# Full attention on float32r: two row tiles of 12-bit parts, maxima over 1024 keys at a time, exponentials kept in the bias tables

## The chip, the core and the metric

The kernel runs on one core of a Trainium2 chip. The metric is the time of one launch in microseconds (us) of device time. The engines are TensorE (PE in the profile, its weight loads PEld), VectorE (DVE), ScalarE (ACT), GpSimd (POOL) and SyncE (SP), which here only issues DMAs.

## What is computed

The input is one sequence of 2048 tokens with 128 features. It goes through eight residual blocks, each of which begins with a layer norm: a causal mean, a mixture of experts, full attention with 16 heads of 8 features, the same mixture of experts again, a two-head rotary attention, a second mixture of experts, a windowed attention with 16 heads, and that second mixture again. The change concerns the third block and one step of the fourth:

```
qkv = x @ W_qkv + b_qkv
q, k, v = jnp.split(qkv, 3, axis=2)          # each to (B, N, 16, 8), here (1, 2048, 16, 8)
energy = jnp.einsum('bqhe,bkhe->bqhk', q, k)
attn = jax.nn.softmax(energy, axis=-1) / sqrt(E)
out = jnp.einsum('bihv,bvhd->bihd', attn, v)
return out.reshape(B, N, E) @ W_out + b_out
```

Per head that is a 2048 by 2048 matrix of scores over 8 features, its row maxima, its exponentials, and their product with 8 columns of values (and one column of ones, which gives the sums).

## The kernel before

The host program is straight-line code for each engine, with semaphores between the engines. `network` (L1967) runs the blocks in turn. Full attention is `attention_narrow` (L2005) with `FullHead` (L929): `project_heads` (L828), `attend` (L1029), `project_out` (L1345).

`project_heads` computes q and k, splits each float32 value into three bfloat16 parts and stores them to DRAM (`parts_scratch`, L925). `attend` works head by head. For each head SP stacks the parts in SBUF (L1115, L1117) as 72 rows, so that one bfloat16 matmul sums the nine products of parts. A ring of three stacks (`RING`) lets the next heads be loaded early.

In the step of head t, four engines work on three things at once:

- Maxima of head t+1. `take_max` (L1168) makes one bank of 512 keys for 128 queries (L1175), 64 banks per head, in a ring of three PSUM banks; DVE reduces each bank to one column of `part_max` (L1282).
- Exponentials of head t. `scores` (L1180) makes the transposed scores, 128 keys by 512 queries, 64 banks per head, in another ring of three banks (L1188). Three added rows carry the negated maxima. ACT takes the exponential of each bank into `p` (L1268).
- Weighted sums of head t. `weigh` (L1195) multiplies the exponentials of 128 keys by the values, as four float32 matmuls that write the four 32-row quarters of one bank (L1201). There are 16 such groups per head, one after every four banks of exponentials.

The head's maxima are negated on DVE (L1298 to L1303), turned by PE (L1213), copied (L1309) and put into the stack by DMA (L1122). The sums are copied by ACT (L1260), turned by PE (L1220) and normalised by DVE (L1314, L1316). The 16 heads run as three written out, three rounds of a hardware loop over three heads (`steps`), and four written out.

PE issues in the order that `step` writes. These are the waits that couple PE to ACT and DVE, V and U being 64 and BANKS 3:

```
pe.wait_ge(exp_ready, t.j * V + (v + 1 - BANKS))      # scores: bank of exponential v-3 is free
pe.wait_ge(max_taken, t.j * U + (u + 1 - BANKS))      # take_max: bank of maximum u-3 is free
pe.wait_ge(exp_ready, t.j * V + head.exps_before(g))  # weigh: the four exponentials of the group
act.wait_ge(scores_ready, t.j * V + (v + 1))          # ACT: scores of bank v are made
```

After the block, `moe` (L1999) runs the experts with weights and bias tables that have lain in SBUF since the start of the program.

Of the kernel before, what the change touches and what calls it, by code (L numbers as in the profile page):

```python
# [14 lines left out]
F32 = mybir.dt.float32  # L15
# [913 lines left out]
class FullHead:  # L929

    MAX_UNITS = NT * (T // BANK)
    EXP_UNITS = NT * (T // BANK)
    PV_GROUPS = NT
    P_RING, P_COLS = 4, T
    MASKED = False

    LATE_AT, COPY_AT, TURN_AT, NEG_AT = 2, 3, 8, 58
    EARLY, MAX_OVER = 8, 53

    @staticmethod
    def max_unit(u):
        return u // 4, slice(u % 4 * BANK, (u % 4 + 1) * BANK), None

    @staticmethod
    def exp_unit(v):
        cols = slice(v % 4 * BANK, (v % 4 + 1) * BANK)  # L950
        return v // 4, cols, None, cols, v // 4 % 4

    @staticmethod
    def groups_after(v):
        return max((v - 2) // 4, 0)

    @staticmethod
    def exps_before(g):
        return 4 * g + 4

    @staticmethod
    def groups_before(v):
        return v // 4 - 3

    @staticmethod
    def group(g):
        return [(q, slice(0, BANK), g, g % 4, slice(q * BANK, (q + 1) * BANK), g == 0, g == NT - 1) for q in range(4)]

    @staticmethod
    def out_tiles(attn):  # L970
        return attn.rearrange("p (g c) d -> p c g d", c=4)


# [371 lines left out]
def project_out(nc, m, name, w):  # L1345
# [5 lines left out]
    with nc.Block() as block:  # L1351
# [22 lines left out]
        @block.vector  # L1374
        def _(dve):
            for b in range(NT // 4):
                dve.wait_ge(y_ready, b + 1)
                tiles = m.x[:, 4 * b:4 * b + 4, :]
                nc.vector.tensor_tensor(tiles, m.ps[:, 4 + b, :].rearrange("p (c d) -> p c d", d=D), tiles,
                                        ALU.add).then_inc(y_added, 1)  # L1380
                dve.wait_ge(y_added, b + 1)
                tile_statistics(nc, m, range(4 * b, 4 * b + 4))

# [432 lines left out]
def expert_weights(nc, m, A, layer, ctx, loads_before):  # L1816
# [29 lines left out]
    if layer == 0:  # L1846
# [4 lines left out]
                        (b3, everywhere(A["L0_ffn_b3"]))]  # L1851
    else:
# [53 lines left out]
def memory(nc, ctx):  # L1906
# [54 lines left out]
    m.parts_dram = nc.dram_tensor("parts_scratch", (2, 3, D, T), BF16, kind="Internal").ap()  # L1961
    m.xn_dram = nc.dram_tensor("xn_scratch", (T, D), F32, kind="Internal").ap()
# [4 lines left out]
def network(nc, A, out):  # L1967
    with ExitStack() as ctx:
        m = memory(nc, ctx)
        (narrow0, narrow1, wide), attention_transfers = attention_weights(nc, m, A)  # L1970
        with ExitStack() as layer0:
# [7 lines left out]
            with nc.cleanup_on_exit():  # L1979
                attention_narrow(nc, m, "full", narrow0, FullHead)  # L1980
            with nc.cleanup_on_exit():
                moe(nc, m, "moe0b", w)
# [57 lines left out]
```

## Time and profile before

| | us |
|---|---|
| three runs | 2401.84, 2408.39, 2412.22 (median 2408.39) |
| span of the profiled execution (the page gives no other time for it) | 2406.3 |
| PE busy, over the whole span | 1988.3 (83%) |
| DVE busy | 1464.2 (61%) |
| ACT busy | 1086.5 (45%) |
| POOL busy | 575.8 (24%) |
| mean granted TensorE clock | 0.892 of full |
| PE's max matmuls of full attention (L1175), 1024 | 405.7 busy |
| PE's score matmuls (L1188), 1024 | 387.2 busy |
| DVE's reductions of full attention (L1282), 1024 | 635.7 busy, 682 ns each |
| ACT's exponentials of full attention (L1268), 1024 | 539.3 busy, 601 ns each |

Busy time is time in which at least one instruction of the engine is under way. Instructions of one engine overlap: a duration is longer than the distance from one start to the next, and the distance is what limits a dense stretch. The stage of the change is found on the page in slices 5 to 18 of 40: full attention's first matmul starts at 298.9 us and the last exponential at 1105.5 us.

### The profile page before, as it was taken

How to read it: one execution, taken by the hardware profiler on the slowest of the kernel's cores; microseconds unless marked ns; L12 is line 12 of the kernel's file. 1: busy time of each engine (PE TensorE's matmuls, PEld its weight loads, DVE VectorE, ACT ScalarE, POOL GpSimd, SP SyncE). 2: the span in 40 equal slices, each digit the busy share in tenths (PEclk: the TensorE clock that was granted, in tenths of full speed). 3: DMA queues.
4: the chain of work that ended last, by engine and by line, in shares of the span. 5: the costliest groups of instructions: out<-in, count | busy, mean ns of one | idle time of the engine just before them, and what ended most of it. 6: DMA issues, size and time to landing. Idle time of an engine off the chain costs nothing. (4 is left out here: it accounts for less than half of the span.)

```text
span 2406.3 us, 41291 instructions
## 1 busy us (share of the span) xinstructions
PE 1988.3 (83%) x11510; PEld 973.6 (40%) x11511; DVE 1464.2 (61%) x3129; ACT 1086.5 (45%) x2059; POOL 575.8 (24%) x624
## 2 busy tenths in 40 slices
PE   3598399999999999996796499997794588888794
PEld 3354113233222232323454455545563255555562
DVE  4665488888788888853666654433443555554433
ACT  1233417777677677774233323333233344445332
POOL 1454100000000000000554246662473100000464
PEclk8799659999899999998798699998997688888997
DMA  7012200000000000000012000004012200000012
GB/s 240 22 36 51 80 16 11 11 15 18 12 11 12 19 13 11 11 1 18 25 36 60 1 1 1 1 1 141 22 46 54 83 32 35 36 31 19 22 44 73
DMA packets 62484, 82.73 MB, mean 34 GB/s; under 512 B 10211, under 2 KB 47715, under 8 KB 61795
## 3 DMA queue, kind: packets, MB, share of 16 engines
q1 hardware_dynamic: 52322, 60.07, 7.7%
q0 software_dynamic: 9984, 20.47, 3.3%
q8 instruction: 91, 1.49, 0.3%
q14 instruction: 87, 0.70, 0.1%
HBM read 58.28 MB, written 21.76 MB: 33 GB/s over the span
## 5 line engine op out<-in xcount | busy, mean ns | idle before, releaser
L1282 DVE TENSOR_REDUCE full_part_max<-ps 128x1 f32<-128x512 f32 x1024 | 635.7, 682 | 105.4 <-PE ps L1175 104.4
L1268 ACT ACTIVATE full_p<-ps 128x512 f32<-128x512 f32 x1024 | 539.3, 601 | 273.0 <-PE ps L1188 270.3
L1175 PE MATMUL ps<-full_ks,full_qs 72*128 72x512 bf16 x1024 | 405.7, 404 | 23.8 <-DMA full_ks<-ones_bf 23.8
L1188 PE MATMUL ps<-full_qs,full_ks 75*128 75x512 bf16 x1024 | 387.2, 388 | 9.9 <-issue 5.5
L1201 PE MATMUL ps<-full_p,full_vh 128*32 128x512 f32 x2048 | 277.8, 615 | 0.8 <-ACT full_p L1268 0.7
L1188 PEld LDWEIGHTS ps<-full_qs,full_ks 75*128 75x128 bf16 x1024 | 98.2, 98 | 318.8 <-ACT full_p L1268 234.7
L1268 ACT ACTIVATE window_p<-ps 128x384 f32<-128x384 f32 (+1 forms) x256 | 117.8, 480 | 171.5 <-PE ps L1166 167.8
L1282 DVE TENSOR_REDUCE window_top<-ps 128x1 f32<-128x384 f32 (+1 forms) x256 | 132.5, 538 | 75.0 <-PE ps L1166 74.2
L1175 PEld LDWEIGHTS ps<-full_ks,full_qs 72*128 72x128 bf16 x1024 | 101.3, 99 | 186.6 <-DVE full_part_max L1282 92.6
L1146 POOL COPY full_vh<-xn 128x128 f32 (+1 forms) x16 | 4.6, 295 | 683.5 <-PE ps L1201 683.5
L1640 POOL TENSOR_TENSOR wide_total<-wide_total,wide_p 128x512 f32<-128x512 f32 x112 | 143.1, 1278 | 72.0 <-ACT wide_p L1738 66.3
L1166 PE MATMUL ps<-far,ident_bf 128*128 128x256 bf16 (+1 forms) x512 | 151.4, 298 | 0.0
L1738 ACT ACTIVATE wide_p<-ps 128x512 f32<-128x512 f32 x128 | 76.6, 599 | 160.5 <-PE ps L1663 158.3
L208 PE MATMUL ps<-ident,xn 128*128 128x128 f32 x128 | 29.6, 420 | 144.0 <-DVE xn L183 144.0
L1750 DVE TENSOR_REDUCE wide_part_max<-ps 128x1 f32<-128x512 f32 x128 | 84.8, 688 | 101.1 <-PE ps L1651 101.1
L1175 PE MATMUL ps<-window_ks,window_qs 72*128 72x384 bf16 (+1 forms) x256 | 94.2, 369 | 58.7 <-DMA window_ks<-parts_scratch 33.7
L1188 PE MATMUL ps<-window_qs,window_ks 75*128 75x384 bf16 (+1 forms) x256 | 91.8, 361 | 0.6 <-DMA window_qs<-window_neg_row 0.4
L208 PEld LDWEIGHTS ps<-ident,xn 128*128 128x128 f32 x128 | 24.4, 210 | 147.2 <-DVE xn L183 145.0
L706 DVE TENSOR_TENSOR moe0a_experts_h<-ps,L_b 128x512 f32<-128x512 f32 x78 | 53.9, 691 | 39.5 <-PE ps L662 18.6
L706 DVE TENSOR_TENSOR moe0b_experts_h<-ps,L_b 128x512 f32<-128x512 f32 x78 | 53.9, 691 | 39.5 <-PE ps L662 18.4
L1201 PEld LDWEIGHTS ps<-full_p,full_vh 128*32 128x32 f32 x2048 | 40.5, 108 | 85.7 <-ACT full_p L1268 67.8
L1650 PE MATMUL ps<-wide_k_high,wide_q 128*128 128x512 f32 x128 | 68.6, 536 | 2.4 <-POOL wide_three L1629 2.4
(544 smaller groups left out, 3302.3 us busy)
## 6 DMA issues: line engine op xcount, KB each, us to landing
full_qs<-parts_scratch SPq DMA_DIRECT2D x48, 96.0 KB
full_ks<-parts_scratch SPq DMA_DIRECT2D x48, 96.0 KB
window_qs<-parts_scratch SPq DMA_DIRECT2D x48, 96.0 KB
window_ks<-parts_scratch SPq DMA_DIRECT2D x48, 96.0 KB
L_w<-in_L_ffn_W SPq DMA_DIRECT2D x2, 2048.0 KB, 11.4
L_b<-in_L_ffn_b SPq DMA_DIRECT2D x2, 2048.0 KB, 11.9
xn_scratch<-xn SPq DMA_DIRECT2D x16, 256.0 KB, 2.6
parts_scratch<-full_in_parts SPq DMA_DIRECT2D x6, 512.0 KB, 3.7
```

The costliest lines, as they stand in the source:

```text
L208: last = nc.tensor.transpose(m.ps[:, i // 4, (i % 4) * P:(i % 4 + 1) * P], m.xn[:, i, :], m.ident[:])
L706: nc.vector.tensor_tensor(out[:, t.s % 2, :], ps, bias(e), ALU.add).then_inc(biased, 1)
L1166: return nc.tensor.matmul(sides, m.ident_bf[:], far, start=False, stop=True)
L1175: last = nc.tensor.matmul(bank, qs[t.s][0:ROWS, qt * P:(qt + 1) * P], ks[t.s][0:ROWS, keys], start=True, stop=not head.MASKED)
L1188: last = nc.tensor.matmul(bank, ks[t.s][:, kt * P:(kt + 1) * P], qs[t.s][:, queries], start=True, stop=not head.MASKED)
L1201: last = nc.tensor.matmul(m.ps[q * VC:(q + 1) * VC, OUT_BANK, cols], vh[:, t.s, kt, :], p[:, ring, p_cols], start=start, stop=stop)
L1268: nc.scalar.activation(p[:, ring, p_cols], exp_bank(t, v)[:, 0:queries.stop - queries.start], ACT.Exp, scale=w.scale).then_inc(exp_ready, 1)
L1282: nc.vector.tensor_reduce(to[:, u:u + 1], max_bank(t, u)[:, 0:keys.stop - keys.start], AX.X, ALU.max).then_inc(max_taken, 1)
L1640: nc.gpsimd.tensor_tensor(sums, before, p[:, g % P_RING, :], ALU.add).then_inc(summed, 1)
L1650: nc.tensor.matmul(bank, q, c.k_high[:, h, keys], start=True, stop=False)
L1738: nc.scalar.activation(p[:, g % P_RING, :], m.ps[:, g % BANKS, :], ACT.Exp, scale=w.scale).then_inc(exp_ready, 1)
L1750: nc.vector.tensor_reduce(part_max[:, u:u + 1], m.ps[:, BANKS + g % BANKS, :], AX.X, ALU.max).then_inc(max_taken, 1)
```

## The change

Full attention gets functions of its own, `attention_full`, `project_full` and `attend_full`; windowed attention keeps the old ones.

- Parts. q and k are split into two float32 parts each, the upper one with 12 bits cut off by a mask, and all four products are stacked: 4 x 8 = 32 rows, a row of zeros, and two rows for the negated maxima. The matmuls read them as float32r.
- Two row tiles. The keys are halved. The stack of keys 0 to 1023 lies in SBUF rows 0 to 34 and that of keys 1024 to 2047 in rows 64 to 98, each beside its own copy of the queries. Every max and every score is a pair of matmuls, one on each half of TensorE's rows, that write two different PSUM banks.
- Maxima. A pair fills two banks, and DVE reduces both in one instruction over 1024 keys: 32 per head where there were 64. The pairs go to two slots of two banks (banks 3 to 6) in turn. The turned maxima and the turned sums use the same slots, in the same order of turns.
- Exponentials. A "beat" is a pair of score matmuls and two exponentials, 32 beats per head, still in a ring of three PSUM banks. The exponentials lie in the two bias tables b1 and b2 of the experts, which are loaded from DRAM again (2 x 2048 KB) in the routing step of the second mixture.
- Weighted sums are the same 16 groups of four float32 matmuls.

The core of the diff:

```diff
+            def take_max(t, u, use, where):
+                i, b = u // 2, u % 2
+                if u == 0:
+                    pe.wait_ge(stacked[t.s], t.turn * 4 * 16)
+                if not (isinstance(use, int) and use < 2):
+                    pe.wait_ge(slot_taken, use - 1)
+                for g in range(2):
+                    rows = slice(g * GROUP, g * GROUP + ZERO + 1)
+                    last = nc.tensor.matmul(where[:, g, :], c.qs[t.s][rows, i * P:(i + 1) * P],
+                                            c.ks[t.s][rows, b * BANK:(b + 1) * BANK], start=True, stop=True)
+                last.then_inc(slot_filled, 1)
+
+            def scores(t, beat):
+                kp, qc = beat // 4, beat % 4
+                if beat == 0:
+                    pe.wait_ge(neg_rows, (t.j + 1) * 32)
+                if not (t.is_at(0) and beat == 0):
+                    pe.wait_ge(exp_ready, t.j * 2 * BEATS + (2 * beat - 1))
+                for g in range(2):
+                    rows = slice(g * GROUP, g * GROUP + ROWS_USED)
+                    bank = (t.c * 2 * BEATS + 2 * beat + g) % EXP_BANKS
+                    last = nc.tensor.matmul(m.ps[:, bank, :], c.ks[t.s][rows, kp * P:(kp + 1) * P],
+                                            c.qs[t.s][rows, qc * BANK:(qc + 1) * BANK], start=True, stop=True)
+                last.then_inc(scores_ready, 1)
...
+    def group_at(g):
+
+        return 6 if g == 0 else 5 + 2 * g
...
+            def step(t):
+                used, first = 0, first_use(t)
+                for beat in range(BEATS):
+                    scores(t, beat)
+                    for g in range(G):
+                        if not t.is_at(0) and group_at(g) == beat + BEATS:
+                            weigh(t.shifted(-1), g)
+                    while used < uses(t) and used < (beat + 1) * USES // BEATS - (OUT_AT if t.is_at(LAST) else 0):
+                        kind, head, u = use_of(t, used)
...
+                        used += 1
+                    for g in range(G):
+                        if group_at(g) == beat:
+                            weigh(t, g)
...
+                    act.wait_ge(scores_ready, t.j * BEATS + (beat + 1))
+                    if qc == 0 and not (t.is_at(0) and kp < 2):
+                        act.wait_ge(pv_done, t.j * G + (2 * kp - 2))
+                    for g in range(2):
+                        bank = (t.c * 2 * BEATS + 2 * beat + g) % EXP_BANKS
+                        nc.scalar.activation(p[kp % 2 * 2 + g][:, qc * BANK:(qc + 1) * BANK], m.ps[:, bank, :], ACT.Exp,
+                                             scale=w.scale).then_inc(exp_ready, 1)
...
+                for dst in (m.k_dram,) if X else (m.q_dram[:, 0], m.q_dram[:, 1]):
+                    sp.dma_start(dst[:, :, cols], parts[X][:, :, cols]).then_inc(parts_stored, 16)
...
-                attention_narrow(nc, m, "full", narrow0, FullHead)
+                attention_full(nc, m, "full", narrow0)
+            w.transfers = w.bias_transfers
+            w.loads += 16 * len(w.transfers)
             with nc.cleanup_on_exit():
-                moe(nc, m, "moe0b", w)
+                moe(nc, m, "moe0b", w, load=True)
```

What stands on PE in the middle of the second head. L1188 is a score matmul, L1175 a max matmul, L1201 the four matmuls of a weighted sum. Before:

```order
L1201 MATMUL ps<-full_p,full_vh 32x512 x4
L1188 MATMUL ps<-full_qs,full_ks 128x512
L1175 MATMUL ps<-full_ks,full_qs 128x512
L1188 MATMUL ps<-full_qs,full_ks 128x512
L1175 MATMUL ps<-full_ks,full_qs 128x512
L1188 MATMUL ps<-full_qs,full_ks 128x512
L1175 MATMUL ps<-full_ks,full_qs 128x512
L1188 MATMUL ps<-full_qs,full_ks 128x512
L1175 MATMUL ps<-full_ks,full_qs 128x512
L1201 MATMUL ps<-full_p,full_vh 32x512 x4
```

The same place in the changed kernel, where L1622 is a pair of scores, L1609 a pair of maxima and L1634 the weighted sum (its exponentials are now in L_b, the bias tables):

```order
L1634 MATMUL ps<-L_b,full_vh 32x512 x4
L1622 MATMUL ps<-full_qs,full_ks 128x512 x2
L1609 MATMUL ps<-full_ks,full_qs 128x512 x2
L1622 MATMUL ps<-full_qs,full_ks 128x512 x2
L1609 MATMUL ps<-full_ks,full_qs 128x512 x2
L1634 MATMUL ps<-L_b,full_vh 32x512 x4
```

Between two weighted sums there are still eight matmuls, but they stand as four pairs, and PE meets two waits for ACT instead of four. A weighted sum follows every second beat.

On DVE, one head's maxima from its first to its last, before (L1282 is the reduction of one bank, L1298 to L1303 the negation, L1309 the copy of the turned maxima, L1314 and L1316 the normalisation of the head before):

```order
L1309 COPY full_neg_row<-ps 48x128
L1282 TENSOR_REDUCE full_part_max<-ps 128x1 x16
L1314 RECIPROCAL full_recip<-ps 128x16
L1316 TENSOR_TENSOR tok<-ps,full_recip 128x4x4x8
L1282 TENSOR_REDUCE full_part_max<-ps 128x1 x48
L1298 TENSOR_REDUCE full_top<-full_part_max 128x16
```

and in the changed kernel, where L1715 reduces two banks at once, L1728 to L1732 negate and L1738 copies:

```order
L1738 COPY full_neg_row<-ps 32x128
L1715 TENSOR_REDUCE full_part_max<-ps 128x1 x15
L1743 RECIPROCAL full_recip<-ps 128x16
L1745 TENSOR_TENSOR tok<-ps,full_recip 128x4x4x8
L1715 TENSOR_REDUCE full_part_max<-ps 128x1 x15
L1728 TENSOR_REDUCE full_top<-full_part_max 128x16
L1729 TENSOR_SCALAR full_top<-full_top 128x16
L1730 TENSOR_SCALAR full_neg<-full_top 128x16
L1732 TENSOR_TENSOR full_neg<-full_top,full_neg 128x16
L1715 TENSOR_REDUCE full_part_max<-ps 128x1 x2
```

Two reductions of the following head now stand between the negation and the copy of its result, so that 32 reductions make a head.

## Rows read from the trace of the kernel before

**Rows 1.** Windows over the stage: us, busy of PE, PEld, DVE, ACT, POOL, clock, DMA, GB/s.
```profile
299.00:344.00 45.00, 42.63 (x75) 7.61 (x76) 43.46 (x77) 0.00 (x0) 0.00 (x0) 0.50 0.04 15
344.00:1107.00 763.00, 752.16 (x4099) 222.46 (x4097) 615.97 (x1074) 544.71 (x1039) 3.84 (x13) 0.98 0.04 12
```

**Rows 2.** Timeline of PE in the third head: start, us, engine, line, operation.
```profile
413.45 0.39 PE L1188 MATMUL ps<-full_qs,full_ks 75*128 75x512 bf16 x1
413.68 0.38 PE L1175 MATMUL ps<-full_ks,full_qs 72*128 72x512 bf16 x1
...
414.99 0.38 PE L1175 MATMUL ps<-full_ks,full_qs 72*128 72x512 bf16 x1
415.30 1.06 PE L1201 MATMUL ps<-full_p,full_vh 128*32 128x512 f32 x8
416.30 0.39 PE L1188 MATMUL ps<-full_qs,full_ks 75*128 75x512 bf16 x1
```

**Rows 3.** Timeline of ACT and DVE in the same stretch.
```profile
414.10 2.48 DVE L1282 TENSOR_REDUCE full_part_max<-ps 128x1 f32<-128x512 f32 x4 [0.36 <-PE ps L1175]
...
413.88 2.06 ACT L1268 ACTIVATE full_p<-ps 128x512 f32<-128x512 f32 x4 [0.78 <-PE ps L1188]
```

**Rows 4.** Starts of the copy of the turned maxima, one per head.
```profile
L1309 DVE COPY full_neg_row<-ps x1: 216/216/216, 391.4 to 391.4; 48x128 bf16<-48x128 bf16 x1
L1309 DVE COPY full_neg_row<-ps x1: 217/217/217, 438.1 to 438.1; 48x128 bf16<-48x128 bf16 x1
...
L1309 DVE COPY full_neg_row<-ps x1: 217/217/217, 578.9 to 578.9; 48x128 bf16<-48x128 bf16 x1
L1309 DVE COPY full_neg_row<-ps x1: 217/217/217, 625.9 to 625.9; 48x128 bf16<-48x128 bf16 x1
```

**Rows 5.** Timeline of the last head, which has no maxima beside it.
```profile
1086.28 2.06 ACT L1268 ACTIVATE full_p<-ps 128x512 f32<-128x512 f32 x4 [0.33 <-PE ps L1188]
1086.93 0.10 PEld L1188 LDWEIGHTS ps<-full_qs,full_ks 75*128 75x128 bf16 x1 [0.75 <-ACT full_p L1268]
...
1087.25 0.16 PEld L1201 LDWEIGHTS ps<-full_p,full_vh 128*32 128x32 f32 x8 [0.23 <-issue]
...
1088.68 2.06 ACT L1268 ACTIVATE full_p<-ps 128x512 f32<-128x512 f32 x4 [0.33 <-PE ps L1188]
```

**Rows 6.** Timeline of a head in the hardware loop.
```profile
600.93 0.39 PE L1188 MATMUL ps<-full_qs,full_ks 75*128 75x512 bf16 x1
...
601.46 2.06 ACT L1268 ACTIVATE full_p<-ps 128x512 f32<-128x512 f32 x4 [0.78 <-PE ps L1188]
```

**Rows 7.** Timeline of float32r matmuls in the two-head attention.
```profile
1451.73 0.50 PE L1661 MATMUL ps<-wide_q,wide_k_high 128*128 128x512 f32 x1
...
1452.07 0.40 PE L1662 MATMUL ps<-wide_q,wide_k_low 128*128 128x512 f32 x1
...
1453.01 0.40 PE L1661 MATMUL ps<-wide_q,wide_k_high 128*128 128x512 f32 x1
...
1453.24 0.39 PE L1662 MATMUL ps<-wide_q,wide_k_low 128*128 128x512 f32 x1
```

**Rows 8.** Timeline of the turned sums on PE, second head.
```profile
401.84 0.60 PE L1220 MATMUL ps<-ident,full_out 128*128 128x128 f32 x4
```

**Rows 9.** Timeline and window at the first max matmul of the stage.
```profile
287.07 0.91 SPq L1115 DMA_DIRECT2D full_qs<-parts_scratch  x1
...
298.94 1.46 PE L1175 MATMUL ps<-full_ks,full_qs 72*128 72x512 bf16 x3 [23.76 <-DMA full_ks<-ones_bf]
...
292.00:294.00 2.00, 0.00 (x0) 0.00 (x0) 0.00 (x0) 0.00 (x0) 0.00 (x0) 0.50 0.19 80
```

**Rows 10.** DMA issues of the page: the load of the bias tables, KB each, us to landing.
```profile
L_b<-in_L_ffn_b SPq DMA_DIRECT2D x2, 2048.0 KB, 11.9
```

**Rows 11.** The slow clock in the first head, and a window of the experts stage.
```profile
349.67 1.94 PE L1201 MATMUL ps<-full_p,full_vh 128*32 128x512 f32 x8
...
1220.00:1230.00 10.00, 8.49 (x41) 4.56 (x38) 5.30 (x11) 2.92 (x5) 4.48 (x7) 1.00 0.14 33
```

More of the change, by code:

```diff
@@ L926, in _ @@
             sp.wait_ge(parts_stored, 6 * 16)
[L929 to L971, printed above, removed]
 class WindowHead:
@@ L1382, in _, with set_fixed_rows @@
                 tile_statistics(nc, m, range(4 * b, 4 * b + 4))
+KEYS = T // 2
+GROUP = 2 * 32
+STACK = 4 * HD
+ZERO, NEG_ROWS = STACK, STACK + 1
+ROWS_USED = STACK + 3
+SPLIT_BITS = 0xFFFFF000
+def set_fixed_rows(nc, pool, c, r, link):
+    for g in range(2):
+        ones, zero = slice(g * GROUP + ZERO, (g + 1) * GROUP), slice(g * GROUP + ZERO, g * GROUP + ZERO + 1)
+        link(nc.gpsimd.memset(c.ks[r][ones, :].bitcast(F32), 1.0))
+        link(nc.gpsimd.memset(c.ks[r][zero, :].bitcast(F32), 0.0))
+        link(nc.gpsimd.memset(c.qs[r][zero, :].bitcast(F32), 0.0))
@@ new lines, in attention_full @@
+def attention_full(nc, m, name, w):
+    layernorm(nc, m, f"{name}_ln")
+    with ExitStack() as ctx:
+        c = Named()
+        c.ring = 3
+        c.qs = [ctx.enter_context(nc.sbuf_tensor(f"{name}_qs{r}", [P, T], F32R)) for r in range(c.ring)]
+        c.ks = [ctx.enter_context(nc.sbuf_tensor(f"{name}_ks{r}", [P, KEYS], F32R)) for r in range(c.ring)]
+        c.p = [b[:].rearrange("p (r e) f -> p r (e f)", r=2) for b in (m.b1, m.b2)]
+        project_full(nc, m, f"{name}_in", w, c)
+        attend_full(nc, m, name, w, c)
+    project_out(nc, m, f"{name}_out", w)
@@ L1851, in expert_weights @@
                         (b3, everywhere(A["L0_ffn_b3"]))]
+        w.bias_transfers = [(b1, everywhere(A["L0_ffn_b1"])), (b2, everywhere(A["L0_ffn_b2"]))]
     else:
@@ L1961, in memory @@
     m.parts_dram = nc.dram_tensor("parts_scratch", (2, 3, D, T), BF16, kind="Internal").ap()
+    m.q_dram = nc.dram_tensor("q_halves_scratch", (D, 2, 2, T), F32, kind="Internal").ap()
+    m.k_dram = nc.dram_tensor("k_halves_scratch", (D, 2, T), F32, kind="Internal").ap()
     m.xn_dram = nc.dram_tensor("xn_scratch", (T, D), F32, kind="Internal").ap()
```

313 lines of the change are left out of this document (added).

## The prediction

> **What bounds the kernel now.** I read the windows over the stage first. In the main part of full attention PE is busy 752 of 763 us at an almost full clock, DVE 616 and ACT 545 [rows 1]. Busy PE may still be waiting, so the next view is PE's timeline within one head. There four banks of scores and four of maxima start 0.22 us apart without a gap, the weighted sum starts 0.31 after the last of them, and the next score starts 1.00 after that; the whole repeats every 2.85 us (413.45 to 416.30) [rows 2]. ACT and DVE stand still for 0.78 and 0.36 us in each such cycle, both waiting for PE [rows 3]. So PE's streaming bounds the stage: 16 cycles of 2.85 are 45.6 us, and a head takes 46.7 us where it is written out and 47.0 in the hardware loop [rows 4]; the 1.1 to 1.4 us beyond are the turned sums and maxima.
>
> What the two other engines could do alone: ACT starts exponentials (2.06 - 0.60) / 3 = 0.49 us apart, so four take 1.95; DVE starts reductions (2.48 - 0.68) / 3 = 0.60 apart, so four take 2.40 (the 0.60 and 0.68 are the durations of a single one, as the table before gives them) [rows 3].
>
> **The change, step by step.** The obvious sum is this: eight matmuls of 0.22 become four pairs, 0.9 us of PE's cycle go, and DVE's 2.40 would be next, which gives 38 us a head and some 110 us in all. I do not believe it, since it leaves out the length of the way from ACT to PE and back. With three banks filled two at a time, `scores` of a beat must wait until the *first* exponential of the beat before is finished. One exponential alone then covers the making of the next pair. That loop must be summed.
>
> (1) From the start of an exponential to PE's next score that waits for it: 1086.28 to 1086.93, 0.65 us [rows 5].
>
> (2) From the start of that score to the exponential of its bank: 413.45 to 413.88, 0.43 us [rows 2, 3]. In the hardware loop the same step takes 0.53 (600.93 to 601.46) [rows 6]. I take that at its face for nine of the heads.
>
> (3) The matmuls are float32r now. After a wait, the next one starts 0.34 us later (1451.73 to 1452.07); in a dense run the distance is 0.23 [rows 7]. So the weight load of a float32r matmul that follows a wait is exposed by 0.11; the bfloat16 pair in rows 2 shows 0.23 against 0.22, about nothing. Step (2) is then 0.54.
>
> (4) A pair on two row tiles. No matmul of the old kernel stands on row tiles. The nearest row is the weighted sum, four matmuls on four column tiles: its eight weight loads are over in 0.16 us [rows 5], and its two passes over 512 columns for each tile are over in 1.00, where a single float32r matmul of 512 columns takes 0.23 [rows 2, 7]. Column tiles thus load and stream side by side. From below a pair costs what one matmul costs, 0.23; from above it costs two after each other, 0.46. I take 0.23, the nearer row. The Trainium skill, "TensorEngine Tiling (Array Packing)", section Key Properties, says that different tiles load weights and multiply in parallel; the rows above show it for column tiles, and none shows it for row tiles.
>
> (5) A beat without a weighted sum, "light", is ruled by the loop: 0.54 + 0.65 = 1.19 us. PE's own work in it is 0.11 + 2 x 0.23 = 0.57, and it idles for the rest.
>
> (6) A beat with a weighted sum, "heavy", is ruled by PE: exposed load 0.11, the scores 0.23, then from the maxima to the sum 0.31, then 1.00 until the next scores: 1.65 us. ACT needs only 1.19 and waits.
>
> (7) Light and heavy beats alternate, 16 of each: 1.19 + 1.65 = 2.84 us, against 2.85 now. The saving of PE's time goes into waiting. In the loop it is 2.94.
>
> (8) Per head on top: the four transposes of the turned sums (0.60) [rows 8] stand in a heavy beat in place of a pair (0.23), +0.4 with the start; two heavy beats carry a second pair of maxima, 2 x 0.23; ACT's copy of the sums stands in a light beat and delays it by about 0.1; the turned maxima stand in a light beat, in PE's idle time. Together 1.0 us.
>
> The Trainium skill, the same page and section, also says that a change of tiling mode drains TensorE. The entry to the weighted sum shows 0.31 - 0.22 = 0.09 us [rows 2], and that is in (6). By that rule the turned sums, which stood among full-array matmuls, now need two more changes, about 0.2 us a head and 3 us in all; the sum leaves it out.
>
> (9) DVE: the reduction over 1024 elements costs from 0.60 (no more than now) to 1.20 (two of now) from start to start; at 1.20, two are 2.40 of 2.84 us. It is not what ends last, and a slot is needed again only two pairs later. If that cover were gone, DVE's rate would set 2.40 a cycle, less than is there anyway.
>
> Heads 0 to 14: six written out take 16 x 2.84 + 1.0 = 46.4 against 46.7, which saves 1.8 in all; nine in the loop take 16 x 2.94 + 1.0 = 48.0 against 47.0, which costs 9.0. The last head has no maxima: now 2.40 a cycle (1086.28 to 1088.68, bound by PE and ACT) [rows 5], then 0.11 + 0.31 + 1.00 + 1.19 = 2.61, so 16 x 0.21 = +3.4. After the last exponential two weighted sums are left instead of one, +1.0.
>
> (10) Before the loop. The first head's maxima take DVE 64 x 0.60 = 38.4 us of the 45 [rows 1]; 32 x 1.20 is the same, and from below half. PE is far from the bound there. Two more reductions stand before the copy of the negated maxima. I take 0, with -6 as the lower end. The projection stores 6 MB instead of 3, but each piece as soon as it is split; the first stack is 768 KB instead of 612, at 80 GB/s 9.6 us instead of 7.6, in the 11.9 us between 287.07 and 298.94 [rows 9]. I take 0, from -5 to +5.
>
> (11) The bias tables are loaded again, two transfers of 2048 KB, 11.9 us to landing [rows 10], issued where routing begins. The layer norm's stores are ahead of them and the whole routing beside them; the first addition of a bias comes in the experts stage. Cost 0; uncovered it would be 12. SP's queue carries six issues a head instead of seven; the row of negated maxima is due six beats before the next head begins, about 8 us for a transfer that issues in less than 1 us [rows 9]. Cost 0.
>
> Sum: -1.8 + 9.0 + 3.4 + 1.0 = +11.6 us on the span of 2406.3, so 2417.9. The median of the runs is 2.1 above that span, which gives 2420.0.
>
> **Rivals.** *Weight loads of the two row tiles go one after the other.* Then the second matmul of a pair is 0.11 later: +0.11 in a light beat, +0.10 in a heavy one, 16 x 0.21 = 3.4 us a head, 54 for 16 heads: 2474. For it: no row shows row tiles, and a load of 128 columns exposes 0.11 where the column tiles load only 32 each. Against it: eight loads in 0.16 [rows 5]. The point from which it decides is whether the second load of a pair starts with the first or after it.
>
> *The row tiles do not stream side by side either.* A pair takes 0.46: +0.46 in a heavy beat, +0.23 in a light one, 11 us a head, 177 in all: 2597. For it only that no row excludes it.
>
> *The clock falls.* While DVE sets the pace, the granted clock is 0.50, which is 1.2 GHz [rows 1], and a weighted sum then takes 1.94 instead of 1.06 [rows 11, 2]. In the new cycle PE idles for some 0.6 of 2.84 us. With 0.9 more for each sum and 0.2 for each pair a cycle would be about 4.4, 25 us a head, over 2800. Against it: an experts window with PE busy 8.49 of 10 us stays at 1.00, 2.4 GHz [rows 11].
>
> *Faster: the exposed load is not there.* If a matmul on half the rows begins right after a wait, as the bfloat16 one does (0.23 against 0.22) [rows 2], 0.11 goes from both beats: cycle 2.62, in the loop 2.72. A head is then 42.9 and 44.5: -22.8 and -22.5, the last head 0, the tail +1: -44, so 2364. If only the loop's 0.10 is missing, the time is 2406. It would decide from 0.02 us a cycle on, since 256 cycles make 5 us of that.
>
> **How the numbers follow.** The forecast case, a pair that costs what one costs, gets 0.55; its own range is 2400 to 2440, from the loop's 0.10 there or not (14 us) and the ends of (10). Loads in turn get 0.17, streams in turn 0.06, the slow clock 0.05, the missing load 0.17. A measurement of this kernel can tell about 0.5% from no change, 12 us: 2396 to 2420. The forecast lies at that edge, so I split its case 0.30 same, 0.20 slower, 0.05 faster. With the rivals: faster 0.22, same 0.30, slower 0.48. The range must hold eight of ten: 2370 to 2480 leaves out half of the faster case and the two dear rivals.
>
> **What would show it.** In the changed trace: PE idle before the scores of a light beat, released by ACT, about 0.6 us; ACT idle in both beats, released by PE; DVE idle 0.4 us or more a cycle, so no engine dense; cycles of 2.84 in the written-out heads and 2.94 in the loop; the two weight loads of a pair less than 0.02 us apart. The forecast is wrong if the dense engine of the new cycle is DVE (then it is faster than I say), if the two loads stand 0.11 apart, or if the granted clock in the stage is below the present 0.98.

## The result: 2560 us against 2406, and the profile after

The changed kernel takes 2560.1 us (median of four runs, 2514.2 to 2587.8) against 2406.0. The ratio of 1.049, with an interval of 1.042 to 1.056, rests on the two quicker runs alone (2514.2 and 2537.2), as the two others lie more than 1.5% above the quickest. The forecast was 2420 with a range of 2370 to 2480. The profiled run has a span of 2581.3 us, 175.0 more than before.

Where they are: the first reduction of maxima starts at 296.4 (299.6 before), the last weighted sum at 1283.9 (1106.6), and from there to the end it takes 1297.4 us (1299.7). So nothing is lost outside the stage. The page's costliest groups of the changed kernel (line, engine, operation, count | busy, mean ns | idle before, released by):

```profile
L1715 DVE TENSOR_REDUCE full_part_max<-ps 128x1 f32<-128x1024 f32 x512 | 612.9, 1222 | 262.0 <-PE ps L1609 259.5
L1703 ACT ACTIVATE L_b<-ps 128x512 f32<-128x512 f32 x1024 | 556.1, 595 | 428.3 <-PE ps L1622 413.5
L1622 PE MATMUL ps<-full_qs,full_ks 35*128 35x512 f32 x1024 | 316.2, 615 | 119.4 <-ACT L_b L1703 113.5
L1634 PE MATMUL ps<-L_b,full_vh 128*32 128x512 f32 x2048 | 366.1, 797 | 0.0
```

DVE and ACT wait for PE, as forecast, but a score takes 615 ns, where a pair is over in 500 at full clock (the lines below). The windows say why (busy us of PE, PEld, DVE, ACT, POOL; granted clock, DMA share, GB/s):

```profile
344.00:500.00 156.00, 145.99 (x550) 42.81 (x546) 88.08 (x83) 76.77 (x142) 0.58 (x2) 0.50 0.04 11
500.00:645.00 145.00, 119.84 (x787) 39.16 (x783) 118.03 (x117) 104.91 (x195) 0.86 (x3) 0.99 0.07 18
645.00:700.00 55.00, 51.35 (x199) 14.62 (x191) 29.39 (x30) 25.43 (x47) 0.00 (x0) 0.50 0.01 1
344.00:1284.00 940.00, 817.37 (x4087) 248.13 (x4083) 589.43 (x577) 560.60 (x1037) 3.75 (x13) 0.74 0.05 12
```

The reader is to see the third number from the end, the granted clock: 0.50 (1.2 GHz) in the first 156 us, 0.99 (2.4 GHz) in the next 145, then 0.50 again; 0.74 as a mean, where it was 0.98 [rows 1]. In 344:500 ACT makes 142 exponentials and copies in 156 us, in 500:645 195 in 145. How much of the program lies at 0.50 differs from run to run, and the time goes with it: the mean clock is 0.844, 0.833, 0.811 and 0.807 in the runs of 2514, 2537, 2583 and 2588 us, a spread of 74 us where before had 10. And PE is busier where the clock is low (146 of 156 us) than where it is full (120 of 145).

At full clock the new cycle is there, step by step (timeline, a head in the loop: start, us, engine, line, operation, wait before):

```profile
562.02 1.06 PE L1634 MATMUL ps<-L_b,full_vh 128*32 128x512 f32 x8
563.02 0.19 PEld L1622 LDWEIGHTS ps<-full_qs,full_ks 35*128 35x128 f32 x2 [0.84 <-ACT L_b L1703]
563.02 0.50 PE L1622 MATMUL ps<-full_qs,full_ks 35*128 35x512 f32 x2
...
563.65 2.28 ACT L1703 ACTIVATE L_b<-ps 128x512 f32<-128x512 f32 x4 [1.30 <-PE ps L1622]
...
564.30 0.50 PE L1622 MATMUL ps<-full_qs,full_ks 35*128 35x512 f32 x2 [0.55 <-ACT L_b L1703]
...
565.97 0.50 PE L1622 MATMUL ps<-full_qs,full_ks 35*128 35x512 f32 x2
```

Two weight loads are over in 0.19 us, as long as a single one takes in r3's trace below (0.18 to 0.19), and the two matmuls of a pair together in 0.50: the row tiles load and stream side by side. The Trainium skill, "TensorEngine Tiling (Array Packing)", section Key Properties, says so of different tiles, and this trace agrees for row tiles. From exponential to score it is 0.65 (563.65 to 564.30), from score to exponential 0.63, the light beat 1.28, the heavy one 1.67 (564.30 to 565.97), the cycle 2.95. At the low clock:

```profile
421.81 0.79 PE L1622 MATMUL ps<-full_qs,full_ks 35*128 35x512 f32 x2 [0.27 <-ACT L_b L1703]
...
423.30 0.79 PE L1622 MATMUL ps<-full_qs,full_ks 35*128 35x512 f32 x2 [0.27 <-ACT L_b L1703]
...
424.45 1.93 PE L1634 MATMUL ps<-L_b,full_vh 128*32 128x512 f32 x8
426.31 0.79 PE L1622 MATMUL ps<-full_qs,full_ks 35*128 35x512 f32 x2
```

Light 1.49, heavy 3.01, cycle 4.50 us. The question is what took the clock.

### The profile page after: what moved, and what is told of

Read it like the earlier page. It is cut to its first block and busy times, and to the rows that moved or that the text cites. A ratio compares the mean times of both kernels' runs of the same rounds, so it can differ in the third digit from the quotient of the medians.

```text
span 2581.3 us, 38611 instructions
## 1 busy us (share of the span) xinstructions
PE 2044.1 (79%) x11492; PEld 1003.9 (39%) x11511; DVE 1446.6 (56%) x2601; ACT 1095.1 (42%) x2043; POOL 597.7 (23%) x642
## 5 line engine op out<-in xcount | busy, mean ns | idle before, releaser
L1715 DVE TENSOR_REDUCE full_part_max<-ps 128x1 f32<-128x1024 f32 x512 | 612.9, 1222 | 262.0 <-PE ps L1609 259.5
L1703 ACT ACTIVATE L_b<-ps 128x512 f32<-128x512 f32 x1024 | 556.1, 595 | 428.3 <-PE ps L1622 413.5
L1622 PE MATMUL ps<-full_qs,full_ks 35*128 35x512 f32 x1024 | 316.2, 615 | 119.4 <-ACT L_b L1703 113.5
L1634 PE MATMUL ps<-L_b,full_vh 128*32 128x512 f32 x2048 | 366.1, 797 | 0.0
L1622 PEld LDWEIGHTS ps<-full_qs,full_ks 35*128 35x128 f32 x1024 | 118.0, 227 | 519.9 <-ACT L_b L1703 384.2
L1609 PE MATMUL ps<-full_ks,full_qs 33*128 33x512 f32 x1024 | 266.6, 521 | 37.7 <-DMA full_ks<-k_halves_scratch 21.3
L1609 PEld LDWEIGHTS ps<-full_ks,full_qs 33*128 33x128 f32 x1024 | 125.7, 242 | 107.1 <-DVE full_part_max L1715 55.3
L1634 PEld LDWEIGHTS ps<-L_b,full_vh 128*32 128x32 f32 x2048 | 45.3, 121 | 109.6 <-ACT L_b L1703 90.2
```

Of the source, the lines that this page charges most:

```text
L1609: last = nc.tensor.matmul(where[:, g, :], c.qs[t.s][rows, i * P:(i + 1) * P], c.ks[t.s][rows, b * BANK:(b + 1) * BANK], start=True, stop=True)
L1622: last = nc.tensor.matmul(m.ps[:, bank, :], c.ks[t.s][rows, kp * P:(kp + 1) * P], c.qs[t.s][rows, qc * BANK:(qc + 1) * BANK], start=True, ...
L1634: last = nc.tensor.matmul(m.ps[q * VC:(q + 1) * VC, OUT_BANK, :], vh[:, t.s, kp + 8 * half, :], p[kp % 2 * 2 + half][:, q * BANK:(q + 1) * ...
L1703: nc.scalar.activation(p[kp % 2 * 2 + g][:, qc * BANK:(qc + 1) * BANK], m.ps[:, bank, :], ACT.Exp, scale=w.scale).then_inc(exp_ready, 1)
L1715: nc.vector.tensor_reduce(part_max[:, u:u + 1], where.rearrange("p a k -> p (a k)"), AX.X, ALU.max).then_inc(slot_taken, 1)
```

## Experiments

Each run is compared with the kernel before in the same session (2400.6 to 2410.6 us). "Changed" is the changed kernel.

### 1. Is it PE's idle time? More matmuls of two kinds, other waits

The first three edit the changed kernel: two more matmuls on row tiles in each light beat; two matmuls over the whole array there instead; a wait for each score bank by itself. The fourth gives the exponentials four banks.

```
r1  take_max, light beats:  for _ in range(1 + 2): the pair of row-tile matmuls
r2  take_max, light beats:  for _ in range(2): matmul(where[:, 0, :], ident_bf, ones)   # 128 rows
r3  scores:  one wait on exp_ready and one signal for each g, not for the pair
r4  EXP_BANKS 3 -> 4; maxima in a ring of three single banks, 1024 reductions over 512
```

> The changed kernel with more work: in each of the 16 beats of a head without a weighted sum, the pair of max matmuls is made three times into the same two banks (same operands, same result), so that TensorE's idle time of about 0.6 us in such a beat is filled with 2 x 0.23 us of row-tile matmuls. Theory A (the granted clock falls because TensorE idles in the light beats): the clock in the stage stays at 1.00 (2.4 GHz), a cycle of two beats takes 2.85 to 2.95 us, 2410 to 2435 us in all, about 100 less than the changed kernel with more matmuls. Theory B (a matmul on half of the array's rows counts for less, so filling with them does not hold the clock): long stretches at 0.50 stay, and there the extra matmuls cost 0.5 us a light beat: 2560 to 2700 us. Theory C (the clock has nothing to do with this kernel's order, a disturbance): no difference from the changed kernel beyond its own spread of 2514 to 2588.

> The changed kernel with two added bfloat16 matmuls on the full array (128 x 128 weights, 512 columns of ones, 0.22 us each) ahead of the max pair of each beat without a weighted sum; they write a bank that the pair overwrites, so results are unchanged. Theory A (idle time): like the fill with row tiles, clock 1.00, 2410 to 2440 us. Theory B (half of the rows counts for less): here the clock stays at 1.00 and the time is 2410 to 2440, while the fill with row tiles stays slow; only this pair of runs tells the two apart. Two more changes of tiling mode a light beat, 0.1 us each, may show as up to 0.2 us a cycle, 50 us in all.

> The changed kernel, but each score matmul waits for its own bank (the first of a pair for exponential 2b-3, the second for 2b-2) and signals by itself, and the exponential waits for its own bank. The three-bank ring stays. Forecast of my loop (start of an exponential to start of the next one of its bank 0.65 + 0.54 us): the first score of a pair is no longer held by the 1.19 us loop, a cycle of two beats goes from 2.84 at full clock to 2.55 to 2.70 us, TensorE idles less than 0.2 us a light beat, and by theory A the clock stays at 1.00: 2340 to 2380 us. If the pairs lose their overlap and that costs more than the wait (rival), a cycle is 2.8 to 3.0 and the time 2400 to 2450. If the half-filled array holds the clock down (theory B), stretches at 0.50 remain and the time is above 2480.

> The changed kernel with four PSUM banks for scores instead of three (so that a pair waits for the pair before the last, exponential 2b-3) and the maxima in a ring of three single banks, each reduced by an instruction of its own over 512 keys, 64 a head. The light beat's loop of 1.19 us is gone; VectorE's 64 x 0.60 us and TensorE's 2.2 us a cycle are next: 2.45 to 2.65 us a cycle, TensorE idle 0.2 to 0.4 us of it. With the clock at 1.00 the time is 2320 to 2370 us. If the clock follows idle time of that size (theory A in a strict form) or the half array (theory B), stretches at 0.50 appear and the time is above 2450. If the loop was not what held the light beat, a cycle stays at 2.84.

Measured: r1 2624 us (2552 to 2738), r2 2514 (2512 to 2516), r3 2589 (2543 to 2629), r4 2659 (2610 to 2685). Windows over the stage of r1 and of r2, then one of r3 and one of r4:

```profile
344.00:1319.00 975.00, 927.04 (x4979) 366.38 (x4977) 579.50 (x578) 561.59 (x1039) 3.78 (x13) 0.73 0.05 12
```
```profile
344.00:1216.00 872.00, 818.16 (x4533) 255.85 (x4531) 578.97 (x577) 560.80 (x1037) 3.75 (x13) 0.88 0.05 13
```
```profile
550.00:600.00 50.00, 50.00 (x180) 17.37 (x179) 26.55 (x28) 22.70 (x45) 0.00 (x0) 0.50 0.00 1
```
```profile
600.00:650.00 50.00, 50.00 (x180) 18.16 (x177) 29.51 (x52) 23.31 (x45) 0.00 (x0) 0.50 0.00 1
```

r3 and r4 have PE busy for 50.00 of 50 us at 0.50. So it is not idle time that holds the clock down once it is low; whether idle time lets it fall is not settled by these windows, and section 5 comes back to it. r1 and r2 keep PE about as busy (95% and 94%), r1 with more matmuls; the one with row tiles stays at 0.73, the one with the whole array rises to 0.88 and its runs agree within 4 us. This points to how the matmuls stand in the array. The Trainium skill, "TensorE: Matmul & The Clock Gate", section What's actually happening, tells that a monitor sets the clock by how busy TensorE has been; in the rows of r3 and r4 TensorE is busy without a gap by the profile's count, and the granted clock is 0.50.

The own aims of r3 and r4 failed too. At full clock the cycle of r3 was 2.91 (expected was 2.55 to 2.70), and that of r4 2.94 (2.45 to 2.65): with single reductions the weight load of the second matmul of a pair of maxima waited 0.75 us for DVE.

### 2. Tiles, rows, or float32r

```
r5  before:  maxima and scores over rows 0:64 instead of 0:72 and 0:75
r6  before:  scores alone over rows 0:64
r7  changed: each matmul of maxima and scores over rows 0:128, the pair one after the other
r8  changed: operands tile.bitcast(BF16)[:, 1::2], the same two row tiles
```

> The kernel before, with bfloat16 as it was, in which every matmul of maxima and of scores of the full attention uses rows 0 to 63 alone, instead of 72 and 75 (the lowest products and the negated maxima are left out of the sums). Each matmul then sits on one 64-row tile. Theory T (matmuls on row tiles do not hold the granted clock): the clock of the stretch 344 to 1107 us falls visibly under the 0.98 of before, and the time is over 2450 us. Theory F (it is float32r that loses the clock in the changed kernel, not the tiles): the clock stays at 0.98 and the time at 2400 us, give or take 10.

> The kernel before, with only the matmuls of the scores on rows 0 to 63 (negated maxima and the lowest products left out of the sums); the matmuls of the maxima keep 72 rows. Half of the matmuls of this stage are on a row tile and half are not, in turn. Theory T: a clock between that of before and that of the kernel with both on 64 rows, or one that is held if the matmuls over 72 rows are enough; 2400 to 2500 us. It also shows what a change between tile and whole array costs: up to 0.1 us twice an exponential at most, 50 us in the stage. Theory F: 2400 us, give or take 10, clock 0.98.

> The changed kernel, float32r as it is, in which each matmul of a pair runs over all 128 rows (both groups of rows summed; the negated maxima count once, so that the exponentials stay at or under one; the sums are then not the attention's). The two matmuls of a pair then come one after the other, 0.23 us more for each pair. Theory T: the granted clock is held at 0.95 or more in the stage; a light beat grows by one matmul, 1.19 to 1.42 us, a heavy one by two, 1.65 to 2.1, the cycle from 2.84 to about 3.5, and the time is 2580 to 2640 us with little spread between runs. Theory F: the clock falls as in the changed kernel, the matmuls of 0.43 us at half clock bind the cycle at 8 x 0.43 + 1.94 = 5.4 us where it is low, and the time is over 2750 us with the spread of the changed kernel.

> The changed kernel, in which the matmuls of maxima and scores read only the upper halves of the float32 values, as bfloat16 with a stride of two, on the same two row tiles (the products are then those of values cut to bfloat16). Theory T: the granted clock falls as in the changed kernel, below 0.9 as a mean of the program, 2500 to 2600 us. Theory F: the clock is held at 0.95 or more in the stage, and the time is 2400 to 2430 us.

r5 and r6, and r9 below, leave out the lowest products and, in the scores, the negated maxima, so that their exponentials have other values than those of before. In r7 each matmul of a pair sums the rows of both halves of the keys, and its result is not the attention's.

Measured: r5 3004 us, r6 3175, r7 2586 (2583 to 2589), r8 2414 (2397 to 2454). Their stages, in this order:

```profile
344.00:1699.00 1355.00, 1350.27 (x4103) 306.81 (x4102) 676.71 (x1078) 607.95 (x1040) 3.81 (x13) 0.51 0.02 7
```
```profile
400.00:1800.00 1400.00, 1400.00 (x3673) 238.30 (x3672) 637.06 (x1013) 540.50 (x914) 3.82 (x13) 0.50 0.02 6
```
```profile
344.00:1281.00 937.00, 852.03 (x4092) 378.86 (x4091) 597.16 (x579) 561.62 (x1039) 3.76 (x13) 0.99 0.05 12
```
```profile
344.00:1050.00 706.00, 570.05 (x3889) 116.87 (x3887) 576.45 (x576) 528.05 (x978) 3.75 (x13) 0.94 0.06 16
1050.00:1107.00 57.00, 46.85 (x198) 7.43 (x198) 0.55 (x2) 32.58 (x61) 0.00 (x0) 0.53 0.00 1
```

r5 is the sharpest: the kernel before, in bfloat16, with 8 and 11 rows fewer of 72 and 75, is at 1.2 GHz until its last head, with PE busy throughout, and 600 us slower. Neither float32r nor a pair is in its maxima and scores. r6, with 72 rows in every other matmul, is no better, where 2400 to 2500 us was expected; its matmuls start 0.54 apart where r5's start 0.43 apart, which I put down to the change of tiling mode between neighbours. r7 shows that float32r over all rows keeps the clock, and costs 26 us more than the changed kernel. But r8 does not fit theory T: bfloat16 on the same row tiles keeps the clock for most of the time while there are maxima, and loses it in the last head. It is not "tiles" as such.

### 3. The rows in use

```
r9   before:  maxima and scores over rows 0:66
r10  changed: maxima over all 64 rows of each tile; queries' rows 32 to 63 of a tile set to 0
r11  r8 with the edit of r10
r12  r2, and two whole-array matmuls a beat in the last head from beat 10
```

> The kernel before with rows 0 to 65 in every matmul of maxima and scores, two rows more than in the run over 64 rows (3004 us at 0.50). Theory T (it counts that the matmul is placed on a row tile, half of the array): 66 rows need the whole array, the clock is 0.98 in the stage and the time 2400 us, give or take 15. Theory R (it counts how many rows are in use, and 64 is just too few or just fewer): the clock is still far under 0.98, and the time over 2700 us.

> The changed kernel, float32r on two row tiles, in which each matmul of maxima and scores uses all 64 rows of its tile instead of 33 and 35 (the further rows of the queries are zero; the maxima also take in the negated maxima of the head three earlier, which cancels in the ratio). The streams are as long as they were. Theory R: twice the rows, the clock is held at 0.95 or more, and the time is 2410 to 2450 us. Theory T: nothing changes, 2500 to 2600 us, with half of the stage at 0.50.

> The kernel with the upper halves read as bfloat16 on two row tiles (2414 us, 0.97 to 1.00 in the stage but 0.53 in the last head), again with all 64 rows of each tile in use. Theory R: the last head and the ends of the heads keep the clock too, 2360 to 2390 us. Theory T: as without, 2397 to 2454 us, the last head at 0.53.

> The changed kernel with two matmuls over the whole array in each light beat (2514 us), and two in each beat from the tenth of the last head, where there were none and the clock was 0.50 to 0.60. Both theories: the last head keeps the clock and is 70 us instead of about 100 or more, so that the time is 2470 to 2500 us. If the last head stays at 0.50, the matmuls of the filling do not act as the earlier run was read.

In r10 and r11, and in r14 and r15 below, the edit reached the matmuls of the maxima only; the scores kept 35 rows, other than the expectations say. Measured: r9 2610 us (2523 to 2801), r10 2455 (2447 to 2458), r11 2389 (2378 to 2395), r12 2495 (2480 to 2563). In r12 the last head was at 0.81 (its window 1141 to 1196), where a clock that is held was expected.

Three windows of r9:

```profile
550.00:600.00 50.00, 50.00 (x153) 11.27 (x152) 25.69 (x43) 21.76 (x37) 0.00 (x0) 0.50 0.00 1
...
650.00:700.00 50.00, 49.91 (x285) 15.08 (x277) 44.32 (x78) 36.07 (x70) 0.29 (x1) 1.00 0.04 14
...
800.00:850.00 50.00, 50.00 (x152) 11.70 (x149) 25.18 (x42) 22.26 (x38) 0.29 (x1) 0.50 0.04 13
```

With 66 rows the kernel before behaves much as the changed one does: it goes to and fro between the two clocks, and even its fastest run, 2523 us, is 115 us over before. So in this kernel the number of rows counts: 64, 66, and 72 with 75 give 3004, 2610 and 2407 us, and between the first two nothing but two rows differs.

What the rows change is seen where the clock falls. Before at the end of a round of the hardware loop, then r9 at such an end:

```profile
630.00:635.00 5.00, 2.14 (x12) 0.64 (x13) 1.99 (x4) 1.72 (x4) 0.00 (x0) 1.00 0.17 47
635.00:650.00 15.00, 15.00 (x53) 4.27 (x45) 7.92 (x14) 6.83 (x13) 0.30 (x1) 0.54 0.07 28
```
```profile
745.00:750.00 5.00, 2.71 (x16) 0.56 (x13) 3.21 (x6) 2.39 (x5) 0.00 (x0) 1.00 0.08 12
750.00:935.00 185.00, 183.79 (x548) 43.78 (x552) 95.28 (x151) 81.40 (x138) 0.88 (x3) 0.50 0.03 10
```

Both pause (PE busy 2.14 and 2.71 of 5 us), and both fall to 0.50 behind the pause. Before is at full clock again within the next 15 us; r9 stays at 0.50 for 185 us with PE busy 183.79 of them. The pause is the same, the way back is not. The changed kernel also falls where no such pause is, as at 645, behind 10 us with PE busy 7.77:

```profile
635.00:645.00 10.00, 7.77 (x56) 2.79 (x52) 8.24 (x8) 7.51 (x15) 0.29 (x1) 1.00 0.26 76
645.00:730.00 85.00, 77.25 (x299) 22.85 (x291) 44.36 (x44) 38.86 (x72) 0.29 (x1) 0.50 0.04 11
```

And r10:

```profile
344.00:1090.00 746.00, 615.23 (x3901) 198.36 (x3899) 586.02 (x576) 530.15 (x982) 3.76 (x13) 0.96 0.06 15
1090.00:1148.00 58.00, 48.30 (x196) 11.58 (x188) 0.55 (x2) 30.99 (x58) 0.00 (x0) 0.56 0.00 1
```

Rows that add only zeros to the maxima bring the clock from 0.74 to 0.96 and take off 105 us. The last head, with 35 rows and no maxima, stays at 0.56.

### 4. Both ways, and the type

```
r13  before:  maxima and scores over all 128 rows, rows 75 to 127 of queries and keys set to 0
r14  r12 with the edit of r10
r15  r11 with the whole-array matmuls in the last head
r16  r8 with a matmul of 8 columns, same weights, ahead of each of maxima and scores
```

> The kernel before, in which the matmuls of maxima and scores use all 128 rows instead of 72 and 75 (the queries' further rows are zero). Theory R (rows in use hold the clock): the stretches at the ends of the heads where it was 0.86 and 0.93 are at 1.00, worth 7 + 3 us, and the start of the stage is up to 5 us later for the zeros: 2385 to 2405 us against 2407. Theory T: no change of the clock, 2400 to 2415 us. If more rows cost time at full clock, each matmul is longer than 0.23 us.

> The changed kernel with both remedies: all 64 rows of each tile in use, and the two matmuls over the whole array in each light beat and in the last head. If the clock was all that failed in the forecast, its stage is at 0.97 or more, and the time is 2420 to 2450 us (the forecast of 2420, and up to 0.1 us a beat for the changes between tiles and whole array), with runs that agree within 10 us. If it stays over 2480 us, something besides the clock was missed.

> The kernel with the upper halves as bfloat16 on two row tiles of 64 rows (2389 us), and two matmuls over the whole array in each beat of the last head from the tenth on. Theory R: the last head, at 0.60 there, keeps the clock and is 20 to 30 us shorter: 2360 to 2375 us.

> The kernel with the upper halves as bfloat16 on two row tiles of 33 and 35 rows (2414 us, clock held), with a matmul of 8 columns with the same weights ahead of each of maxima and scores, so that each pair spends as long in weight loads as a float32r pair does (0.19 us against 0.09). Theory L (it is the greater share of weight loads that loses the clock with float32r): half of the stage is at 0.50, 2500 to 2600 us. Theory F (it is the type): the clock is held, and the longer loads cost 0.1 us in each pair on the path, 2430 to 2460 us.

Measured: r13 2395 us, ratio 0.994 (0.992 to 0.996), stage clock 0.99: more rows make the kernel before faster too, with the stage ended 13.6 us earlier (last weighted sum at 1093.0). It is at 1.00 from 344 to 355, where before has 0.50 to 350 and 0.57 to 360. r14 2462, 12 us over what was expected: its clock is held (0.98) but the filling has its price in changes of mode, 2.87 a cycle for 2.85, and the last head was at 0.81. r15 2389, the same as r11, where 2360 to 2375 was expected: the last head was at 0.90 (1044 to 1091; 0.58 in r11) and the stage ended 7 us earlier, but the median did not move. r16 2449 (2431 to 2477), clock 0.92 in the stage. It does not settle what float32r adds:

```profile
460.33 0.18 PE L1630 MATMUL ps<-full_qs,full_ks 35*128 35x8 bf16 x2 [0.44 <-ACT L_b L1716]
460.37 0.39 PE L1635 MATMUL ps<-full_qs,full_ks 35*128 35x512 bf16 x2
```

The added load delays the pair by 0.04 us, not by the 0.1 of float32r.

### 5. All 64 rows in scores too

```
r17  r10, and in scores:  rows = slice(g * GROUP, (g + 1) * GROUP)
r18  r11, the same
```

> The changed kernel, float32r on two row tiles, with all 64 rows of each tile in use in the matmuls of the maxima and, other than in the run before (2455 us, where the scores kept 35 rows), of the scores too. Theory R (rows in use): the last head holds the clock too and is 27 us shorter, the ends of the heads are at 1.00, and the time is 2415 to 2430 us, the forecast. Theory T (rows of tiles count for less, whatever their number): the last head stays at 0.60, 2440 to 2460 us.

> The kernel with the upper halves read as bfloat16 on two row tiles, with 64 rows in the matmuls of the scores too (2389 us with 64 rows in those of the maxima alone). Theory R: the last head, 52 exponentials in 50 us there, holds the clock and is 25 us shorter: 2355 to 2375 us, faster than both kernels. Theory T: 2380 to 2395 us.

Measured: r17 2415.7 us (2405.5 to 2424.2), ratio 1.0065 (1.004 to 1.010); r18 2362.1 (2357.9 to 2366.1), ratio 0.984 (0.980 to 0.988). r17's stage as a window, two scores of its timeline, and two copies of turned maxima in the loop:

```profile
344.00:1120.00 776.00, 633.70 (x4087) 204.47 (x4087) 585.77 (x578) 560.97 (x1039) 3.79 (x13) 0.98 0.05 15
```
```profile
463.90 0.50 PE L1622 MATMUL ps<-full_qs,full_ks 64*128 64x512 f32 x2 [0.46 <-ACT L_b L1703]
...
466.75 0.50 PE L1622 MATMUL ps<-full_qs,full_ks 64*128 64x512 f32 x2 [0.46 <-ACT L_b L1703]
```
```profile
L1738 DVE COPY full_neg_row<-ps x1: 279/279/279, 526.0 to 526.0; 32x128 f32<-32x128 f32 x1
L1738 DVE COPY full_neg_row<-ps x1: 278/278/278, 574.3 to 574.3; 32x128 f32<-32x128 f32 x1
```

and r18's window and two scores:

```profile
344.00:1067.00 723.00, 574.24 (x4087) 121.69 (x4085) 576.44 (x577) 560.42 (x1037) 3.77 (x13) 0.99 0.06 16
```
```profile
459.95 0.40 PE L1626 MATMUL ps<-full_qs,full_ks 64*128 64x512 bf16 x2 [0.47 <-ACT L_b L1707]
...
462.60 0.40 PE L1626 MATMUL ps<-full_qs,full_ks 64*128 64x512 bf16 x2 [0.47 <-ACT L_b L1707]
```

Only the slice of rows differs between r17 and the changed kernel, with further rows of zeros for the queries: 144 us and the whole miss are gone. The waits are those of the changed kernel, and so is the idle time at full clock:

```profile
360.00:630.00 270.00, 223.44 (x1471) 72.79 (x1471) 223.61 (x221) 199.00 (x369) 1.46 (x5) 1.00 0.06 16
```

PE is busy 83% here, and 83% in the changed kernel's 500 to 645 (119.84 of 145.00), which ended in a fall; r17 has the full clock for 270 us. So idle time of this size does not by itself bring the clock down. A pair over 64 rows takes as long as one over 35. r18, which beats both kernels, does the same in bfloat16 (its products are of values cut to 8 bits, coarser than the 12-bit parts).

| kernel | rows of maxima / scores | stage clock | us |
|---|---|---|---|
| before, r13 | 128 / 128 | 0.99 | 2395 |
| before | 72 / 75 | 0.98 | 2407 |
| before, r9 | 66 / 66 | 0.76 | 2610 |
| before, r5 | 64 / 64 | 0.51 | 3004 |
| changed, r17 | 2 x 64 / 2 x 64 | 0.98 | 2416 |
| changed, r10 | 2 x 64 / 2 x 35 | 0.96, last head 0.56 | 2455 |
| changed | 2 x 33 / 2 x 35 | 0.74 | 2560 |
| bfloat16, r18 | 2 x 64 / 2 x 64 | 0.99 | 2362 |
| bfloat16, r8 | 2 x 33 / 2 x 35 | 0.94, last head 0.53 | 2414 |

Within each arrangement (single matmuls, pairs in float32r, pairs in bfloat16) more rows go with more of the full clock. Between arrangements the number alone does not order the runs. Single matmuls over 64 rows are at 0.51, and pairs with 64 rows on each tile, 128 at once, at 0.98. But bfloat16 pairs with 66 and 70 rows at once are at 0.94, float32r pairs with the same at 0.74, and r6, with 64 and 72 in turn, at 0.50, under r9 with its 66.

## Why the prediction was wrong

- **The step that failed** is the weighing of the rival "The clock falls", which got 0.05. Its price per cycle was right, "about 4.4" against 4.50 measured; it holds for about half of the stage (0.74 is midway between 0.50 and 0.98), which makes 2514 to 2588 us and not "over 2800". The argument against it took the wrong quantity. It compared shares of busy time: PE idle for 0.6 of 2.84 us, against an experts window busy 8.49 of 10 us at 1.00 [rows 11]. r3 and r4 show PE 100% busy at 0.50, and r17 holds 0.98 with PE busy 634 of 776 us; even [rows 1] had PE busy 42.63 of 45 us at 0.50. What changed is the rows in use, 72 and 75 to 33 and 35 on each tile, 66 and 70 for both tiles of a pair, which stood in the rows' own shapes and was never weighed. The text expected the danger from waiting; it came from the slice of rows. It had named a granted clock below 0.98 as a sign of being wrong, and the sign came: 0.74.
- **(1), (2), (3)** held: 0.65; 0.63 in the loop against 0.53 + 0.11; the two weight loads in 0.19, and a light beat of 1.19 in written-out heads (r17: 462.71 to 463.90).
- **(4)** held: a pair costs one matmul, 0.24 from one pair to the next behind it in r8 and r18, so "loads in turn" and "streams in turn" are out.
- **(5) to (7)**: r17's cycle is 2.85 (463.90 to 466.75) against 2.84, the changed kernel's in the loop 2.95 against 2.94.
- **(8)** Heads of r17: 48.3 in the loop (526.0 to 574.3) against 48.0; by the copies before and after the loop its nine take 9.6 us more than before (+9.0 forecast). The six written out take 282.0 against 285.6 before (-3.6; forecast -1.8), but not as forecast: the first takes 45.8 against 51.9, for which the text had no term, and the five others 47.2 each against 46.7, where it had 46.4, +2.5 in all where it had -1.5. The other term that was mis-sized is the last head with its tail: from the last copy to the last weighted sum 53.3 against 43.4, +9.9 where the text had +4.4.
- **(9)** held: a reduction over 1024 takes 1.22, its cost lies between the 0.60 and the 1.20 given, near the upper end, and DVE waits for PE. In the dense run of the first head starts are 1.13 apart (30 in 34.02 us), where two over 512 take 1.20 (64 in 38.36).
- **(10), (11)**: first copy of turned maxima at 335.7 against 339.5, as 32 reductions over 1024 are a little shorter than 64 over 512; the stretch after the stage 2.3 us shorter. Both within what was said.
- **The sum** at full clock: r17 needs 783.0 us from the first copy of the turned maxima to the last weighted sum, before 767.1; the profiled spans differ by 8.2 and the medians by 15.1, against +11.6 forecast. That this is so near is in part luck: the last head and the five written-out ones cost 5.5 and 4.0 us more than said, and the first head, the stretch before the first copy and the one after the stage gave back 6.1, 3.3 and 4.4 us for which the sum had nothing.
- **The faster rival** ("the exposed load is not there", cycle 2.62, 2364 us) is what r18 does: cycle 2.65, 2362 us. Its condition holds for bfloat16 on the same tiles (0.24 after a wait, as in a dense run), and not for float32r (0.34).

**Left open:** why float32r on 33 and 35 rows loses the clock for half of the stage and bfloat16 on the same rows hardly, but for the last head. r16 did not imitate the longer loads closely enough to tell type from load time. That the rows in use take part is shown from both sides, fewer in the kernel before and more in the changed one, and for both types; that they are not all is shown by these two and by r6, which had 68 rows in the mean and never left 0.50. The comparisons of r5 and r9 with before change the values of the exponentials as well; r5 against r9, r13 against before, and r17 against the changed kernel change rows alone. What makes the clock fall and come back is not known beyond that. That r6's 0.11 us more from matmul to matmul is the change of tiling mode is inferred, not tested.

## What to carry to other kernels

Before a matmul is cut to fewer rows, look at the rows that the present ones use and at the granted clock: in the kernel before a cut from 72 and 75 rows to 64 cost 600 us with the same instructions on every engine. Fill spare rows with zeros on one side and take them into the matmul; it costs no time in the stream (0.50 us a pair with 35 rows or 64) and brought back 144 us. When a profile shows a mean clock between the levels and runs spread by per cents, split the stage into windows, compare busy shares at either level, and look at what stood ahead of a fall and how long the way back took, before blaming the waits.

## What was not expected of the hardware

- The granted clock did not follow busy time: PE busy 1400 of 1400 us at 0.50 (r6), 574 of 723 at 0.99 (r18).
- Rows that hold zeros count: r10, r13 and r17 add nothing but products with zero (beside the cancelling maxima), and the clock rises to 0.96 and more (in r10 but for the last head).
- Behind the same short pause of PE the clock came back within 15 us with 72 and 75 rows, and after more than 185 us with 66. One program can so go to and fro between both clocks: r9 ran from 2523 to 2801 us, r18 from 2358 to 2366.
